# Mamba-2 mixer with a routed LoRA layer: out weights in two pairs of halves, loaded into a buffer of their own

### What does this kernel compute?

```python
x = x + layernorm(attn(layernorm(x)))
x = x + layernorm(ffn(layernorm(x)))

# attn
zxbcdt = hidden_states @ in_proj_w.T
gate, xBC, dt = ...                        # 8192, 8192 + 2 * 8 * 128 and 128 channels
xBC = silu(causal_conv4(xBC) + conv_b)     # x, B, C
dt = softplus(dt + dt_bias)
y = chunked_scan(x, B, C, dt, A) + D * x   # the state-space scan
y = y * silu(gate)
var = mean(yg * yg) over the 1024 channels of a group
y = yg * rsqrt(var + EPS) * norm_w
return y @ out_proj_w.T

# ffn
base = x @ base_W.T
top-2 of 28 experts by x @ gate_W.T, softmax, rank-8 LoRA of the chosen two
out = base + lora_out
```

### Which lines change?

`out_raw` is a load buffer for the out weights alone, and `wo_hi` and `wo_lo` have two slots, one for each half of a group. The four scalings of a half's out weights on ScalarE are done two in the first step (`c` 0) and two in the second (`c` 1) of the half before; its two roundings (`wo_hi`) in the second and third step (`c` 1, 2), after the tile's own work and ahead of the SiLU of the tile; the subtractions (`wo_lo`) on VectorE and GpSimd in the fourth step (`c` 3) of the half before. `w_routed` takes the place of a next half in the second half of the last group. For the first half of a sequence, scaling, rounding and subtraction all stand in the opening of the sequence.

```diff
+        out_raw = sb("out_raw", [P, HT, HID])
-        wo_hi = sb("wo_hi", [P, HT, HID], F32R)
-        wo_lo = sb("wo_lo", [P, HT, HID], F32R)
+        wo_hi = sb("wo_hi", [P, 2, HT, HID], F32R)
+        wo_lo = sb("wo_lo", [P, 2, HT, HID], F32R)
...
# sync
+                        if s == 0:
+                            load_out(pick_half(w_out, g, 1), half_no(b, g, 0))
                         if s == 1:
-                            sp.wait_ge(wout_lo_first, half_no(b, g, 0))
-                            load(pick_half(w_gate, g, 1), wout_lo_done, half_no(b, g, 0))
+                            load_gate(pick_half(w_gate, g, 1), gate_no(b, g, 0))
...
-                        if s == 3:
-                            load(pick_half(w_out, g, 1), gate_lo_done, gate_no(b, g, 1))
+                        if s == 4:
+                            if not last:
+                                load_out(pick_half(w_out, g + 1, 0), half_no(b, g, 1))
+                            else:
+                                load_routed(half_no(b, g, 1))
                         if s == 5:
...
+                            load_gate(pick_half(w_gate, g + 1, 0) if not last else w_base, gate_no(b, g, 1))
-                        if s == 7 and not last:
-                            load(pick_half(w_out, g + 1, 0), gate_lo_done, gate_no(b, g + 1, 0))
...
-                sp.wait_ge(gate_lo_done, gate_no(b, GROUPS, 0))
-                sp.dma_start(load_raw[:, 0:2, :].rearrange("p a n -> p (a n)"), w_routed).then_inc(load_in, 16)
...
# scalar, opening of a sequence
-                scale_wout(load_no(b, 0, 0), par_next[:, PAR_NORM:])
+                scale_wout(out_no(b, 0, 0), par_next[:, PAR_NORM:], range(HT))
                 first_silu(HALF_0_TILES - 1)
+                hi_wout(scaled_no(b, 0, 0), 0, 0)
+                hi_wout(scaled_no(b, 0, 0), 0, 1)
...
# scalar, a step
-                        if c == 0:
-                            act.wait_ge(ring_full, ring_no(b, g, ("gate", 0), last) if s == 0 else
-                                        ring_no(b, g, ("out", s - 1), last) + 1)
-                            hi_wout(half_no(b, g, h), 0)
                         if not is_last(last, s):
                             make_decay(g, s + 1)
-                        if c == 0:
-                            hi_wout(half_no(b, g, h), 1)
-                        if not is_last(last, s):
                             hi_xs(g, s + 1)
...
-                            if s == CHUNKS - 1:
-                                scale_wout(load_no(b, g, 2), par[:, PAR_NORM + HT:], tiles)
-                            if s == STEPS - 1:
                                 act.wait_ge(par_in, g * 16 + 16 * (b * (GROUPS + 1) + 3))
-                                scale_wout(load_no(b, g + 1, 0), par_next[:, PAR_NORM:], tiles)
-                        hi_next(g, s, last)
+                            if h == 0 or not last:
+                                scale_wout(out_no(b, g, h + 1), par[:, PAR_NORM + HT:] if h == 0 else par_next[:, PAR_NORM:],
+                                           range(2 * c, 2 * c + 2))
+                        if c in (1, 2):
+
+                            act.wait_ge(ring_full, ring_no(b, g, ("out", s - 1), last) + 1)
+                            if h == 1 and last:
+                                hi_routed(out_no(b, GROUPS, 0), c - 1)
+                            else:
+                                hi_wout(scaled_no(b, g, h + 1), 1 - h, c - 1)
                         for i, tile in enumerate(steps[s]):
                             silu_conv(tile, drained(b, g, ("tile", s, i), last), tile_slot(b, s, i, last))
...
# gpsimd, a step: out of the first (ahead of the next step's xd and xs_lo) and into the fourth (behind them)
-                            if c == 0:
-                                pool.wait_ge(wout_hi_done, 2 * half_no(b, g, h))
-                                nc.gpsimd.tensor_tensor(wo_lo[:, 2:4, :], load_raw[:, 2:4, :], f(wo_hi[:, 2:4, :]),
-                                                        ALU.subtract).then_inc(wout_lo_done, 1)
...
+                        if c == CHUNKS - 1:
+                            if h == 1 and last:
+                                lo_routed(half_no(b, GROUPS, 0))
+                            else:
+                                lo_wout(half_no(b, g, h + 1), 1 - h)
...
# vector, a step: the same for its half of wo_lo, behind make_mix and ahead of yt_lo
-                        if c == 0:
-                            dve.wait_ge(wout_hi_done, 2 * half_no(b, g, h) - 1)
-                            nc.vector.tensor_tensor(wo_lo[:, 0:2, :], load_raw[:, 0:2, :], f(wo_hi[:, 0:2, :]),
-                                                    ALU.subtract).then_inc(wout_lo_first, 1)
                         if not is_last(last, s):
                             make_mix(g, s + 1)
+                        if c == CHUNKS - 1:
+                            if h == 1 and last:
+                                lo_routed(half_no(b, GROUPS, 0))
+                            else:
+                                lo_wout(half_no(b, g, h + 1), 1 - h)
```

More of the change, by code:

```diff
@@ L85 @@
 assert len(RING_G) % RING == 0 and TILES_G % 2 == 0
-LOADS_B = 1 + 4 * GROUPS - 1 + 2
+LOADS_B = 2 * GROUPS + 1
 CREDIT = 2
@@ L297, in half_no, with scaled_no, load_no, out_no @@
         def half_no(b, g, h):
-            return g * 2 + (b * 2 * GROUPS + h + 1)
+            return g * 2 + (b * (2 * GROUPS + 1) + h + 1)
+        def scaled_no(b, g, h):
+            return g * (2 * HT) + (b * 2 * GROUPS + h + 1) * HT
         def gate_no(b, g, h):
-            return g * 2 + (b * (2 * GROUPS + 2) + h + 1)
-        def load_no(b, g, k):
-            return g * (16 * 4) + 16 * (b * LOADS_B + 1 + k + 1)
+            return g * 2 + (b * (2 * GROUPS + 1) + h + 1)
+        def load_no(b, g, h):
+            return g * (16 * 2) + 16 * (b * LOADS_B + h + 1)
+        def out_no(b, g, h):
+            return load_no(b, g, h)
         def par_no(b, g):
@@ L397, in load_tile, with load_gate, load_out, load_routed @@
                 sp.dma_start(tile_raw[:, slot, :], src).then_inc(tile_in[slot], 16)
-            def load(src, split, value):
-                sp.wait_ge(split, value)
+            def load_gate(src, value):
+                sp.wait_ge(gate_lo_done, value)
                 sp.dma_start(load_raw[:, :, :].rearrange("p a n -> p (a n)"), src).then_inc(load_in, 16)
+            def load_out(src, value):
+                sp.wait_ge(wout_lo_first, value)
+                sp.wait_ge(wout_lo_done, value)
+                sp.dma_start(out_raw[:, :, :].rearrange("p a n -> p (a n)"), src).then_inc(out_in, 16)
+            def load_routed(value):
+                sp.wait_ge(wout_lo_first, value)
+                sp.wait_ge(wout_lo_done, value)
+                sp.dma_start(out_raw[:, 0:2, :].rearrange("p a n -> p (a n)"), w_routed).then_inc(out_in, 16)
             def pick_half(w, g, h):
@@ L444, in _ @@
                     if i == 2:
-                        load(w_out[0], gate_lo_done, gate_no(b, 0, 0))
+                        if b:
+                            load_out(w_out[0], half_no(b - 1, GROUPS, 0))
+                        else:
+                            sp.dma_start(out_raw[:, :, :].rearrange("p a n -> p (a n)"), w_out[0]).then_inc(out_in, 16)
                         sp.wait_ge(par_done, par_no(b, -1))
@@ L564, in gate_product, with out_product @@
                         [(wg_hi[:, k, :], wg_lo[:, k, :]) for k in range(KT)]).then_inc(ring_full, 1)
-            def out_product(bank):
+            def out_product(h, bank):
                 product(ring[:, bank, :],
                         [(yt_hi[:, t, :], yt_lo[:, t, :]) for t in range(HT)],
-                        [(wo_hi[:, t, :], wo_lo[:, t, :]) for t in range(HT)]).then_inc(ring_full, 1)
+                        [(wo_hi[:, h, t, :], wo_lo[:, h, t, :]) for t in range(HT)]).then_inc(ring_full, 1)
             def bg_product(c, bank):
@@ L746, in route @@
                     if c == 0:
-                        pe.wait_ge(gate_lo_done, gate_no(b, GROUPS, 1))
+                        pe.wait_ge(wout_lo_first, half_no(b, GROUPS, 0))
+                        pe.wait_ge(wout_lo_done, half_no(b, GROUPS, 0))
                     product(routed[:, c, :], [(xn_hi[:, k, chunk(c)], xn_lo[:, k, chunk(c)]) for k in range(KT)],
-                            [(wo_hi[:, k, 0:ROUTED], wo_lo[:, k, 0:ROUTED]) for k in range(KT)]
+                            [(wo_hi[:, 0, k, 0:ROUTED], wo_lo[:, 0, k, 0:ROUTED]) for k in range(KT)]
                             ).then_inc(routed_ready, 1)
@@ L759, in _ @@
                 banks = [ring[:, n % RING, :] for n in r] + [ps_s[:, :]]
+                pe.wait_ge(gate_lo_done, gate_no(b, GROUPS, 0))
                 for c in range(CHUNKS):
@@ L787, in hi_tile, with hi_load, scale_wout, hi_wout @@
```

(67 more changed lines are left out.)

14 lines of the change are left out of this document (4 added, 10 removed).

### What did one profiled run look like?

How to read it: one execution, slowest core, us unless ns; L and a number is a source line. 1 busy time by engine, 2 the same in 40 slices (tenths; PEclk the granted TensorE clock), 3 DMA queues, 4 the chain that set the end, 5 groups by cost and what they waited for, 6 DMA issues and landing times.

```text
span 1850.0 us, 32004 instructions
## 1 busy us (share of the span) xinstructions
PE 1701.4 (92%) x10152; PEld 1310.0 (71%) x10280; DVE 1416.1 (77%) x2073; ACT 1429.7 (77%) x2146; POOL 983.3 (53%) x840
## 2 busy tenths in 40 slices
PE   4799999999999999998678999999999999999866
PEld 3577777777777777775556777777777777777645
DVE  6777787877878787876677787878787787878765
ACT  3688888888888888887147988888888888888841
POOL 3256655556555566554333655556555566555541
PEclk9899999999999999999789999999999999999987
DMA  5122211222212221111221221212122221212110
GB/s 142 42 76 70 71 51 68 75 70 78 67 52 75 75 69 60 62 53 47 94 83 59 66 81 52 75 70 75 44 77 70 75 70 53 92 52 69 47 58 23
DMA packets 49114, 124.20 MB, mean 67 GB/s; under 512 B 15296, under 2 KB 15936, under 8 KB 40624
## 3 DMA queue, kind: packets, MB, share of 16 engines
q1 hardware_dynamic: 49072, 123.66, 20.3%
HBM read 120.46 MB, written 2.88 MB: 67 GB/s over the span
## 4 chain that ended last, share of the span: by engine, by line
PE 34%; ACT 29%; DVE 14%; issue 13%; DMA 5%; POOL 3%; ACTq 1%; SPq 0%; DVEq 0%; POOLq 0%
PE ring L512 8%; PE ring L513 8%; PE ring L514 8%; DVE conv L1189 6%; ACT L824 5%; DMA load_raw<-w_out 4%; PE ps_s L681 3%; ACT load_raw L801 3%; ACT wo_hi L807 3%; ACT wg_hi L795 3%; PE ps_y L690 3%; ACT ps_diff L921 3%; ACT conv L814 2%; ACT mix_hi L931 2%; ACT L921 2%
## 5 line engine op out<-in xcount | busy, mean ns | idle before, releaser
L1189 DVE SCALAR_TENSOR_TENSOR conv<-ring,par,conv 128x511 f32<-128x511 f32 (+2 forms) x480 | 357.6, 747 | 58.3 <-ACT conv L814 46.2
L1094 POOL TENSOR_TENSOR y<-y_sum,gate 128x512 f32<-128x512 f32 x128 | 165.7, 1294 | 326.0 <-DVE y_sum L1352 304.6
L1033 POOL TENSOR_TENSOR tile_lo<-tile_raw,tile_hi 128x512 fp32r<-128x512 f32 x162 | 208.1, 1292 | 188.9 <-ACT tile_hi L787 188.9
L512 PE MATMUL ring<-xn_hi,tile_hi 128*128 128x512 f32 x648 | 296.0, 457 | 8.0 <-DVE conv L1189 4.4
L1380 DVE TENSOR_TENSOR yt_lo<-ps_x,yt_hi 128x512 fp32r<-128x512 f32 x128 | 88.6, 692 | 222.7 <-ACT yt_hi L970 222.7
L513 PE MATMUL ring<-xn_lo,tile_hi 128*128 128x512 f32 x648 | 255.5, 394 | 0.0
L514 PE MATMUL ring<-xn_hi,tile_lo 128*128 128x512 f32 x648 | 255.1, 394 | 0.0
L512 PE MATMUL ring<-wo_hi,yt_hi 128*128 128x512 f32 x512 | 209.3, 409 | 41.2 <-DVE yt_lo L1380 40.8
L512 PE MATMUL ring<-wg_hi,xn_hi 128*128 128x512 f32 x536 | 220.3, 411 | 2.3 <-POOL wg_lo L1041 2.0
L1041 POOL TENSOR_TENSOR wg_lo<-load_raw,wg_hi 128x512 fp32r<-128x512 f32 x136 | 175.7, 1316 | 69.0 <-ACT wg_hi L795 69.0
L514 PE MATMUL ring<-wg_hi,xn_lo 128*128 128x512 f32 x536 | 210.1, 392 | 0.0
(11 more groups left out here) (177 smaller groups left out, 4379.4 us busy)
## 6 DMA issues: line engine op xcount, KB each, us to landing
tile_raw<-w_xbc SPq DMA_DIRECT2D x160, 256.0 KB, 2.6
load_raw<-w_gate SPq DMA_DIRECT2D x32, 1024.0 KB, 4.9
load_raw<-w_out SPq DMA_DIRECT2D x32, 1024.0 KB, 4.9
part<-x_in SPq DMA_DIRECT2D x2, 1024.0 KB, 9.5
rows_rhs<-cum_rows SPq DMA_DIRECT2D x128, 6.0 KB
rows_lhs<-cum_rows SPq DMA_DIRECT2D x128, 6.0 KB
load_raw<-w_base SPq DMA_DIRECT2D x2, 1024.0 KB, 4.8
x_cm<-x_in SPq DMA_DIRECT2D x2, 1024.0 KB, 5.4
```

The source lines that it names most:

```text
L512: nc.tensor.matmul(dst, lh, rh, start=(k == 0), stop=False)
L1033: nc.gpsimd.tensor_tensor(tile_lo[:, slot, :], tile_raw[:, slot, :], f(tile_hi[:, slot, :]), ALU.subtract).then_inc(tile_lo_done, 1)
L1094: nc.gpsimd.tensor_tensor(y[:, :], y_sum[:, :], gate[:, s % 2, :], ALU.mult).then_inc(y_done, 1)
L1189: ins = nc.vector.scalar_tensor_tensor(out=total[:, d:SEQ], in0=ring[:, bank, 0:SEQ - d], scalar=par[:, o + 3 - d:o + 4 - d], in1=total[:, ...
```

### What were the times without the change?

| what | value |
|---|---|
| time, median of 3 runs | 1853.27 us (1850.06 to 1860.45) |
| the profiled execution: its own time, its span | 1852.21 us, 1850.0 us |
| TensorE (PE) busy | 1701.4 us, 92% |
| ScalarE (ACT) busy | 1429.7 us, 77% |
| VectorE (DVE) busy | 1416.1 us, 77% |
| GpSimd (POOL) busy | 983.3 us, 53% |
| idle time of PE until `yt_lo` (DVE, L1380) was there | 40.8 us in 42 waits, the longest 2.0 us |
| idle time of PE before the transposes of normalized rows (L593), until DVE L1168, L1173 or L1178 | 51.3 us in 8 waits |
| chain that ended last: wait for the landing of `load_raw<-w_out` | 4% of the span |
| chain that ended last: ACT `load_raw` L801 (scaling), ACT `wo_hi` L807 | 3% each |

### What was expected?

The prediction took TensorE to bound the steady groups. Gains of 25 us (full groups), 4 us (last groups) and 7 us (ends), less 4 us (openings), make 32 us less: about 1821, stated as 1823 us, range 1806 to 1843.

### What happened to the run time?

Change in run time: -1.7%.

The changed kernel takes 1821.61 us, median of 4 runs (1820.28 to 1824.0); the kernel before took 1852.4 us beside it. The ratio is 0.983, 95% interval 0.980 to 0.986: 31 us less. The profiled executions have spans of 1821.8 and 1850.0 us, 28.2 us apart; it is these 28.2 us that the traces can account for.

The account below looks back on a forecast made before the run.

Parts of the forecast that it names:

- a gap in the first step of each half: TensorE's standstill there, waiting for `yt_lo`, about 2.0 us a group, closes: 28 us over 14 full groups, 25 counted.
- four scalings and two roundings lie right ahead of it without a pause: On ScalarE, out-weight scalings (2.58 us) and roundings (1.07 and 1.05 us) make `yt_hi` late; the change takes these 4.7 us away.
- They go to the fourth step, where VectorE and GpSimd have room: The `wo_lo` subtractions move to the fourth step, where both engines were said to have room; no size given.
- the pause ahead of the SiLU: ScalarE waits 2.31 us for a SiLU anyway, so most of the scalings and roundings moved ahead of it should be hidden.
- by some tenths: In steps with two tiles the second-step work may come through by some tenths, so 25 of 28 us are counted.
- The rival: No ScalarE room in second step: TensorE delayed in 28 halves, 39 us more, about 1885 us; slower by over 0.5%: 0.06.
- the two last groups: Few tiles there and ScalarE is on the chain: about 2 us less each, 4 us.
- the openings: The opening of each sequence gets the roundings and subtractions: about 2 us more each, -4 us in the sum.
- the end of a sequence: `w_routed`'s landing (3.64 us) and subtraction (3.33 us) leave the chain, part returns: 3.5 us net less each, 7 us.

### Why was the prediction right, and where its reasons were not?

The forecast was 1823 us (1806 to 1843), and 1821.6 us was measured. That the two are 1.4 us apart is partly luck: the terms of the forecast add up to 32 us less, the same stretches of the traces to 28.2 us, and the median times lie 30.8 us apart. Its steps:

**Where the time comes from.** The forecast said that TensorE is the bound but for a gap in the first step of each half, 2.0 us a group, and that this gap closes; it counted 25 us over 14 full groups. The traces show 24.7 us. The main cause is as forecast: TensorE waited for `yt_lo`, behind ScalarE's `yt_hi`, and ScalarE came late because of out-weight work. Its wait for `yt_lo` fell from 40.8 to 16.1 us, the idle time in the first steps of two halves from 0.83 and 1.16 to 0.05 us, and that of a whole group from 2.06 to 0.64 us.

**Which work ahead of `yt_hi` counted.** Here the step of the forecast "four scalings and two roundings lie right ahead of it without a pause" failed as a reading. There was no pause because the scalings filled one: with the scalings moved away, ScalarE waits 2.02 us in their place for VectorE's convolution taps. Moved early on top of an own load buffer, the 2.58 us of scalings gave 3.8 us in 14 groups; the 2.1 us of roundings, which stand behind that pause and right ahead of the decay and `yt_hi`, gave 16.2 us with the subtractions left out as well, and 12.8 us net in the changed kernel, which makes them. The late roundings were thus the largest single cause, half of the 24.7 us. They held the first step of a group's first half: its gap of 1.16 us was still 1.11 us with an own load buffer alone and 0.80 us with the scalings early too, and it was 0 with the roundings early and the subtractions left out (11.85 us long, 11.85 us busy).

**The load buffer.** The forecast had no term for it. A load buffer for the out weights alone, with the loads issued earlier as it allows and nothing else changed, took 8.5 us off the kernel, 8.1 us of it in the full groups: ScalarE had waited 11.0 us in 14 waits for the landing of the out weights. It closed the gap in the first step of the second half (0.83 us before, 0.01 us with the buffer alone). With the scalings left out and the shared buffer kept, this gap closed as well and the full groups took 11.8 us less, so landing and scalings share that part and their prices depend on which goes first. It is part of the gap that the forecast counted, so the sum held without it.

**The subtractions.** "They go to the fourth step, where VectorE and GpSimd have room" was right, and more depends on it than the forecast knew. With buffer, scalings and roundings changed but the subtractions left in the first step the kernel took 1883.8 us, 32 us slower than before, because VectorE's and GpSimd's instructions then run beside each other and hold each other up: VectorE's `acc` took 2.63 instead of 0.75 us, its subtraction 1.94 to 3.08 instead of 1.22 us. With GpSimd's subtraction left out of that kernel it took 1845.8 us, with both left out 1826.1 us.

**The second step.** The forecast took the pause ahead of the SiLU as 2.31 us, but that is the one of the first step; in the second step it was 1.86 and 1.43 us in the kernel before, less than the two scalings and the rounding that went there (2.3 us). In the changed kernel nothing is left of it, so the work comes through by some tenths, as the forecast allowed. The rival, in which TensorE loses by this in every half, did not come about: TensorE is idle for 0.05 us in these steps (399.76 to 411.94 and 449.19 to 464.99 us).

**The ends.** For the two last groups the forecast said 4 us less; it is 6.1 us. For the openings it said 2 us more each; from the scalings to the first `mix_hi` they are 2.0 and 1.7 us longer, about the length of the two roundings (1.99 us) that now stand ahead of the copies of B and C. In the second opening ScalarE also waits 2.9 us for the landing of a tile of `w_xbc`, for which the kernel before has no such wait; its cause stays open. The term that was mis-sized is the end of a sequence, forecast at 3.5 us less each: in the first sequence the time from the last `mix_hi` to the last `xn_lo` of the norm is 1.2 us less, and in the second the time from the last `mix_hi` to the end of the kernel is 0.9 us less. In the kernel before VectorE worked on two chunks of the norm while `w_routed` landed and was split, and then waited 2.03 us only. The first of these lines shows it in VectorE's timeline of the kernel before; the others are GpSimd's in the kernel after:

```profile
896.09 0.55 DVE L1173 TENSOR_SCALAR x_cm<-x_cm,mv,ln_rstd 128x512 f32<-128x512 f32 x1 [2.03 <-POOL ln_rstd L1132]
```

```profile
870.91 1.28 POOL L1075 TENSOR_TENSOR wo_lo<-out_raw,wo_hi 128x512 fp32r<-128x512 f32 x1
872.15 5.46 POOL L1063 TENSOR_TENSOR wg_lo<-load_raw,wg_hi 128x512 fp32r<-128x512 f32 x4
877.71 1.01 POOL L1052 TENSOR_TENSOR ln_rstd<-veps,minus_half 128x4 f32<-128x4 f32 x1
```

The 2.03 us are gone, but the routed weights' subtraction (1.28 us) now stands ahead of that of `w_base`, and the power for the norm starts 17.8 us after the last `mix_hi` (877.71 - 859.93) instead of 16.2 us (888.29 - 872.05). From that power to the last `xn_lo` it is 15.8 us (893.53 - 877.71) instead of 18.5 us (906.81 - 888.29). A transfer of 3.64 us and a subtraction of 3.33 us on the chain of waits were thus worth 2.7 us, the wait of 2.03 us most of it, and 1.5 us of that was given back. The errors of the last groups (2 us too little) and of the ends (5 us too much) are of opposite sign and small beside the groups.

### What carries over to other kernels?

Work that stands in a queue without a pause ahead of the late instruction is not all worth moving: ask for each piece what the engine would wait for in its place. Here the piece behind the last such wait was worth 12.8 us, and the longer piece ahead of it 3.8 us once the landing that shared its slack was out of the way. When one engine's work is moved early, look at what the old order kept apart on the other engines; here the subtractions had to move with the roundings: the kernel with early roundings and late subtractions lost 32 us, and the one that moves both gains 31 us.

### What did the runs show of the hardware that was not expected?

VectorE and GpSimd hold each other up by whole instructions: VectorE's `acc` (two inputs in SBUF) took 2.63 us instead of 0.75 beside GpSimd's subtraction, its `wo_lo` 1.94 to 3.08 instead of 1.22 us, a write of 50 columns 1.02 instead of 0.19 us, and GpSimd's `xs_lo` 2.22 instead of 1.17 us where VectorE came first. VectorE's instructions with an input in PSUM kept their length beside the same kind of GpSimd work: the mixing product 1.22 us beside `state_dec`, three convolution taps 2.31 us beside the subtraction. In the kernel after, the small `par` write takes 1.03 us in the full groups. The profile shows such a hold as a longer instruction and not as a wait.
